# Folding weights between the first landmarks instead of ahead of the first patches

**Profile.** The page is one execution under the profiler, slowest core; times in us unless marked ns, Lnnn a source line. Parts: engine busy times, 40 slices in busy tenths (PEclk is TensorE's granted clock), DMA queues, the critical chain, the costliest instruction groups (busy, mean ns, idle before and its releaser), DMA issues.

```text
span 2500.0 us, 62125 instructions
## 1 busy us (share of the span) xinstructions
PE 2217.7 (89%) x23744; PEld 1692.8 (68%) x23744; DVE 1530.5 (61%) x4075; ACT 1438.8 (58%) x2457; POOL 378.5 (15%) x332
## 2 busy tenths in 40 slices
PE   2756899999999899999999999999999999889986
PEld 2635667777777677777777777777777777667664
DVE  4143577556775577556775577656775567666652
ACT  0031377556665567556775577656675467656664
POOL 0020022111210122101220122101220112110101
PEclk9857999999999999999999999999999999999997
DMA  3302443445344444445444444444445334444441
GB/s 101 98 1 70 133 122 116 121 135 153 120 124 142 132 124 130 126 138 152 122 127 144 122 133 127 138 138 137 125 126 146 107 107 134 122 131 134 146 131 54
DMA packets 196043, 305.50 MB, mean 122 GB/s; under 512 B 19992, under 2 KB 139864, under 8 KB 195400
## 3 DMA queue, kind: packets, MB, share of 16 engines
q1 hardware_dynamic: 195768, 301.64, 41.1%
HBM read 202.78 MB, written 98.79 MB: 121 GB/s over the span
## 4 chain that ended last, share of the span: by engine, by line
PE 71%; ACT 11%; DVE 8%; issue 6%; DMA 3%; SPq 1%; POOL 0%; ACTq 0%; DVEq 0%; POOLq 0%
PE pB L631 11%; PE pA L627 10%; PE pA L500 7%; PE pB L500 7%; PE pS L550 7%; PE pL L647 6%; PE pC L585 4%; PE pL L673 4%; PE pA L505 4%; ACT pt L1026 3%; PE pS L572 3%; ACT r L1026 2%; DMA qd<-qh 1%; ACT L1229 1%; ACT kh L1026 1%
## 5 line engine op out<-in xcount | busy, mean ns | idle before, releaser
L1393 DVE TENSOR_REDUCE mx<-pS 70x4 f32<-70x280 f32 x1024 | 410.4, 441 | 197.9 <-PE pS L550 193.8
L1026 ACT ACTIVATE pt<-pS,lncount 70x560 f32<-70x560 f32 x512 | 369.4, 721 | 179.5 <-PE pS L572 176.7
L1026 ACT ACTIVATE g<-pA,bf1c 128x280 f32<-128x280 f32 x512 | 246.2, 493 | 367.4 <-PE pA L627 366.6
L631 PE MATMUL pB<-g,effn 128*128 128x280 f32 x1024 | 351.1, 434 | 5.1 <-ACT g L1026 3.0
L1405 DVE COPY cxd<-pC 128x140 f32<-128x140 f32 x512 | 154.2, 301 | 286.3 <-PE pC L585 282.4
L627 PE MATMUL pA<-y,effn 128*128 128x280 f32 x1024 | 319.2, 404 | 1.8 <-DVE y L1425 1.5
L550 PEld LDWEIGHTS pS<-ks,qs 127*70 127x70 f16 x4096 | 210.9, 115 | 84.2 <-DVE mx L1393 20.5
L550 PE MATMUL pS<-ks,qs 127*70 127x70 f16 x4096 | 241.5, 201 | 21.9 <-DMA qs<-qd 9.6
L572 PE MATMUL pS<-qs,ks 128*70 128x140 f16 x2048 | 214.8, 227 | 40.4 <-ACT pt L1026 37.0
L572 PEld LDWEIGHTS pS<-qs,ks 128*70 128x70 f16 x2048 | 161.7, 112 | 125.9 <-ACT pt L1026 62.3
L585 PE MATMUL pC<-pt,vtok 128*32 128x70 f32 x8192 | 231.9, 231 | 5.8 <-issue 1.7
(11 more groups left out here) (196 smaller groups left out, 3764.3 us busy)
## 6 DMA issues: line engine op xcount, KB each, us to landing
patches<-x_in SPq DMA_DIRECT2D x48, 784.0 KB, 6.6
sumsd<-cxd SPq DMA_DIRECT2D x64, 560.0 KB, 2.9
effn<-effn_in SPq DMA_DIRECT2D x64, 514.0 KB, 3.6
kd<-kh SPq DMA_DIRECT2D x192, 140.0 KB
qd<-qh SPq DMA_DIRECT2D x192, 140.0 KB
ks<-kd SPq DMA_DIRECT2D x64, 420.0 KB, 4.2
qs<-qd SPq DMA_DIRECT2D x128, 210.0 KB, 3.4
cx<-sumsd SPq DMA_DIRECT2D x64, 280.0 KB
```

The source lines that it names most:

```text
L631: last = mm(pB[:, hf, 0:HC], ef(f, "w2", k * D, (k + 1) * D), halves(g[:, k, :])[:, hf], start=(k == 0), stop=(k == FCH - 1), skip_group_c ...
L1026: return nc.scalar.activation(out_, in_, f, **kw)
L1393: V.tensor_reduce(mx[:, b // 4, 4 * hf:4 * hf + 4, b % 4], pS[0:NT, hf, 0:HC].rearrange("p (h t) -> p h t", h=4), AX, ALU.max)\
```

**Timings so far.**

| what | value |
|---|---|
| time, median of 3 | 2503.01 us (2500.06 to 2505.19) |
| the profiled execution | 2501.83 us |
| its span | 2500.0 us |
| TensorE matmuls busy | 2217.7 us, 89% |
| VectorE busy | 1530.5 us, 61% |
| ScalarE busy | 1438.8 us, 58% |
| GpSimd busy | 378.5 us, 15% |
| mean granted TensorE clock | 0.967 |

**Task.**

```python
tokens = einsum('bpi,hi->bph', patches, W) + b
h = concatenate([concatenate([cls, tokens]) * pos_embed, txt(x_txt)])
h = h + landmark_attention(layernorm(h))     # top 4 of 64 segments, per query
x = layernorm(h)
# each of 8 experts:
ctx = softmax_attention(x) @ Wo.T + bo
x1 = layernorm(x + ctx, g1, be1)
z = gelu(gelu(x1 @ W1.T + bf1) @ W2.T + bf2)
eo = layernorm(x1 + z, g2, be2)
# h + sum over experts of eo * gate (top 2 of 8)
```

**Change tried.** The sixteen parts of the fold move from ahead of unit -2 into unit -1, bodies 2 to 5, four ticks each, ahead of what the landmarks do at that tick. Their sums go to the tiles `pS` and `pC`. The loads for them are issued in unit -2, body 7, behind the patches; the second half of the hidden weights gets tiles of its own. The wait for the fold moves from the first patch to the first expert's key projection. Six large constants are written by GpSimd from the start of the program, with no wait ahead of them, and VectorE waits for the shared tensor only after its own constants.

```diff
             for part in range(3):
                 sp.dma_start(patches[:, part], x_in[0, part]).then_inc(s_patch[part], 16)
-            sp.dma_start(shared[:, :], shared_in).then_inc(s_shared, 16)
+                if part == 0:
+                    sp.dma_start(shared[:, :], shared_in).then_inc(s_shared, 16)
...
-            sp.dma_start(outw[:, 0:E * OW], outw_in).then_inc(s_outw, 16)
...
+            def load_folded():
+                sp.dma_start(outw[:, 0:E * OW], outw_in).then_inc(s_outw, 16)
+                sp.dma_start(g[:, :, :].rearrange("p c n -> p (c n)")[:, 0:4 * (F + 1)], hidw_in[0]).then_inc(s_hidw, 16)
+                for i in range(2):
+                    sp.dma_start(effn[i][:, 0:2 * (F + 1)], hidw_in[1, :, 2 * i * (F + 1):2 * (i + 1) * (F + 1)]).then_inc(s_hidw, 16)
...
+                    if e == 7 and c.static and c.u == -2:
+                        load_folded()
...
             def project_k(c, e):
                 n = c.by(E) + e
+                if c.static and n == 0:
+                    pe.wait_ge(folded_ready, 4)
+                    pe.wait_ge(s_rows, 6)
...
                     at_least(pe, ctx_ready, c.by(UB) + 2 * UB)
-                    if c.static and c.u == -2:
-                        pe.wait_ge(folded_ready, 4)
...
+            def fold(e, part):
+                if e == 2:
+                    if part == 0:
+                        pe.wait_ge(s_outw, 16)
+                    for i in (2 * part, 2 * part + 1):
+                        mm(pS[:, i // 4, (i % 4) * D:(i % 4 + 1) * D], ow(i, "wo"), cc("C"), start=True, stop=True)
+                        last = mm(pC[:, i:i + 1], cc("C"), ow(i, "bo"), start=True, stop=True)
+                elif e == 3:
+                    if part == 0:
+                        pe.wait_ge(folded_ready, 2)
+                    for i in (2 * part, 2 * part + 1):
+                        last = mm(pC[:, E + i:E + i + 1], cwo[:, i, :], ow(i, "bv"), start=True, stop=True)
+                else:
+                    if part == 0:
+                        pe.wait_ge(folded_ready, 3)
+                        pe.wait_ge(s_hidw, 48)
...
+                    for k in range(FCH):
+                        j = 256 + (4 * (e - 4) + part) * FCH + k
+                        last = mm(pC[:, j:j + 1], w[:, at + k * D:at + (k + 1) * D], w[:, at + F:at + F + 1], start=True, stop=True)
...
             def landmarks(c, e, t):
                 lm = c.unit(1)
+                if c.static and c.u == -1 and 2 <= e < 6 and t in (3, 4, 6, 7):
+                    fold(e, (3, 4, 6, 7).index(t))
...
         def _(pool):
+            nc.gpsimd.memset(ks[BAR:KS, :, :, :], ROWK).then_inc(s_rows, 1)
...
+            nc.gpsimd.memset(vtok[0][:, :, :], 1.0).then_inc(s_rows, 1)
...
+            nc.gpsimd.memset(vtok[1][:, :, :], 1.0).then_inc(s_rows, 1)
...
+            nc.gpsimd.memset(qs[0:BAR, :, :, :], 0.0).then_inc(s_rows, 1)
...
+            nc.gpsimd.memset(qs[BAR:KS, :, :, :], ROWK).then_inc(s_rows, 1)
...
+            nc.gpsimd.memset(pt[64:128, :, :], 0.0).then_inc(s_rows, 1)
...
             dve.wait_ge(s_const, 16)
-            dve.wait_ge(s_shared, 48)
...
+            dve.wait_ge(s_shared, 48)
             V.tensor_copy(text_f[:, :], text_i[:, :]).then_inc(s_dve, 1)
...
+                if c.static and c.u == -1 and 2 <= e < 6 and t == 8:
+                    fold(e)
```

More of the change, by code:

```diff
@@ L214, in build @@
         s_out, s_outtext = sem("s_out"), sem("s_outtext")
-        s_init = sem("s_init")
+        s_init, s_rows = sem("s_init"), sem("s_rows")
         s_dve = sem("s_dve")
@@ L718, in lm_weigh @@
                 last.then_inc(ctx_done, 1)
+            def fold(e, part):
[14 more added lines that the diff above has]
+                        pe.wait_ge(s_hidw, 48)
+                    if e == 4:
+                        w, at = g[:, :, :].rearrange("p c n -> p (c n)"), part * (F + 1)
+                    else:
+                        w, at = effn[part // 2], part % 2 * (F + 1)
+                    for k in range(FCH):
+                        j = 256 + (4 * (e - 4) + part) * FCH + k
+                        last = mm(pC[:, j:j + 1], w[:, at + k * D:at + (k + 1) * D], w[:, at + F:at + F + 1], start=True, stop=True)
+                if part == 3 and e != 4:
+                    last.then_inc(folded_done, 1)
             def landmarks(c, e, t):
                 lm = c.unit(1)
+                if c.static and c.u == -1 and 2 <= e < 6 and t in (3, 4, 6, 7):
+                    fold(e, (3, 4, 6, 7).index(t))
                 if lm and e == 0:
@@ L901, in body @@
                 att, nxt, ffn, norm2 = c.expert(e), c.expert(e + 1), c.expert(e - 1), c.expert(e - 2)
+                if c.static and c.u == -1 and e == 0:
+                    pe.wait_ge(s_shared, 48)
+                    pe.wait_ge(s_init, 1)
                 if att:
@@ L993, in _ @@
             pe.wait_ge(s_const, 16)
[L994 to L1011, removed]
             pe.wait_ge(s_tokw, 16)
-            pe.wait_ge(s_shared, 48)
-            pe.wait_ge(s_init, 1)
             def unit(c, bodies):
@@ L1252, in _ @@
         def _(pool):
+            nc.gpsimd.memset(ks[BAR:KS, :, :, :], ROWK).then_inc(s_rows, 1)
+            pool.wait_ge(s_rows, 1)
+            nc.gpsimd.memset(vtok[0][:, :, :], 1.0).then_inc(s_rows, 1)
+            pool.wait_ge(s_rows, 2)
+            nc.gpsimd.memset(vtok[1][:, :, :], 1.0).then_inc(s_rows, 1)
+            pool.wait_ge(s_rows, 3)
+            nc.gpsimd.memset(qs[0:BAR, :, :, :], 0.0).then_inc(s_rows, 1)
+            pool.wait_ge(s_rows, 4)
+            nc.gpsimd.memset(qs[BAR:KS, :, :, :], ROWK).then_inc(s_rows, 1)
+            pool.wait_ge(s_rows, 5)
+            nc.gpsimd.memset(pt[64:128, :, :], 0.0).then_inc(s_rows, 1)
+            pool.wait_ge(s_rows, 6)
             pool.wait_ge(s_init, 1)
@@ L1342, in _ @@
             V.memset(chosen_t[:, :], 0.0).then_inc(s_dve, 1)
-            V.memset(vtok[0][:, :, :], 1.0).then_inc(s_dve, 1)
-            V.memset(vtok[1][:, :, :], 1.0).then_inc(s_dve, 1)
             V.memset(lmv[:, :, :], 0.0).then_inc(s_dve, 1)
             V.memset(gall[:, :, 0:6], 4.0).then_inc(s_dve, 1)
-            V.memset(qs[0:BAR, :, :, :], 0.0).then_inc(s_dve, 1)
-            V.memset(qs[BAR:KS, :, :, :], ROWK).then_inc(s_dve, 1)
-            V.memset(pt[64:128, :, :], 0.0).then_inc(s_dve, 1)
             V.memset(probs_t[64:128, :], 0.0).then_inc(s_dve, 1)
-            V.memset(ks[BAR:KS, :, :, :], ROWK).then_inc(s_dve, 1)
+            dve.wait_ge(s_shared, 48)
             V.tensor_copy(text_f[:, :], text_i[:, :]).then_inc(s_dve, 1)
@@ L1354, in _, with fold @@
             V.tensor_scalar(hA[:, :, T0:NT], bc(sc("txtw")[:, None, :], 1, UB), sc("txtb"), None, ALU.add).then_inc(s_dve, 1)
-            dve.wait_ge(s_dve, 22)
-            V.tensor_scalar(ks[BAR:KS, :, :, :], ks[BAR:KS, :, :, :], cc("I")[BAR:KS, SHIFT:SHIFT + 1], None, ALU.mult).then_inc(s_dve, 1)
-            dve.wait_ge(s_dve, 23)
+            dve.wait_ge(s_dve, 16)
             dve.sem_inc(s_init, 1)
[L1359 to L1368, removed]
+            def fold(e):
+                if e == 2:
+                    dve.wait_ge(folded_done, 1)
+                    V.tensor_copy(cwo[:, :, :].rearrange("p (k e) d -> p k (e d)", k=2), pS[:, :, :]).then_inc(folded_ready, 1)
+                    V.tensor_copy(cbo[:, :], pC[:, 0:E]).then_inc(folded_ready, 1)
+                elif e == 3:
+                    dve.wait_ge(folded_done, 2)
+                    dve.wait_ge(folded_ready, 2)
+                    V.tensor_tensor(cbo[:, :], pC[:, E:2 * E], cbo[:, :], ALU.add).then_inc(folded_ready, 1)
+                elif e == 4:
+                    dve.wait_ge(s_rows, 1)
+                    V.tensor_scalar(ks[BAR:KS, :, :, :], ks[BAR:KS, :, :, :], cc("I")[BAR:KS, SHIFT:SHIFT + 1], None, ALU.mult).then_inc(s_dve, 1)
+                else:
+                    dve.wait_ge(folded_done, 3)
+                    dve.wait_ge(folded_ready, 3)
+                    V.tensor_tensor(bf1c[:, :, :].rearrange("p e c -> p (e c)"), pC[:, 256:256 + E * FCH], hidb[:, :, :].rearrange("p e c -> p (e c)"), ALU.add)\
+                        .then_inc(folded_ready, 1)
             def low_k(c, e):
@@ L1642, in landmarks @@
                         dve.wait_ge(class_counts_ready, c.u + 2)
+                        if c.static and c.u == -1:
+                            dve.wait_ge(s_dve, 17)
                         bar(c, 0, 1)
```

**Effect.** The edit saved 2.4% of the run time.

The kernel takes 2442.5 us (median of 4 executions, 2437.2 to 2443.9), and the kernel before took 2503.1 us on the same chip. The ratio is 0.9755 with a 95% interval of 0.9737 to 0.9773, so 60.6 us are gone. The profiled execution took 2443.9 us, its span 2442.1 us.

A forecast was written before the change was run, and what follows sets the result against it. The prediction took the late first patch at 77 us to bound the kernel, all later work hanging on it. Sum: 2503 - 65 (earlier start) + 15 (folds) + 1 (GpSimd constants) = 2454 us, range 2442 to 2470.

The forecast's parts named there:

- a landing near 12 us: At the start, the first patch needs only its data and the patch weights, and lands near 12 us.
- a lead of 65 us: The whole chain after the first patch matmul moves up by 77 - 12 = 65 us.
- the size of what the folds cost between the landmarks: Folds in sixteen places between the first landmarks, 24 us at full clock, twice that at half, lengthen the chain; 15 us taken.
- the added work lift the clock: Between the first landmarks, more TensorE work should lift the clock part of the time, so 15 us instead of 25 us.
- My lower figure of 6 us: Folds laid into the gaps between the first landmarks lengthen the chain by about 6 us at full clock.
- Where the cost lies: Folds at each second place can hide in a wait such as GpSimd's 2.40 us; behind the others the next matmul is nearly ready.
- The term for GpSimd: Constants on GpSimd take 19 to 51 us, GpSimd is needed first at 44 us: cost 0 to 7 us, 1 taken.
- my slower rival: GpSimd memsets at 4.5 ns each, 104 us in all, hold the first landmarks 60 us: 2523 us; chance of slower 0.02.
- My 23,100 elements: The constants written by GpSimd at the start hold some 23,100 elements per partition.
- the 1 us that I took: Cost taken for GpSimd's constants delaying its first landmark work, out of 0 to 7 us.

**Why the prediction was right on the start and too careful on the folds.**

The main cause of the gain is the earlier start of the patches, and this was foreseen. In the kernel before, the first patch product waited for a chain of loads, constants, folds and a second load, and began at 77.17 us; after the change it waits only for its own load and begins at 11.80 us. All that follows is the same work, so 65.4 us of lead remain 64.7 us when the first embeddings are centred, and 60.6 us of the whole time are gone (2503.1 to 2442.5 us). I had worked out a landing near 12 us and a lead of 65 us.

Neither part does it alone, since each held the start by itself. With the constants on GpSimd but the fold ahead of the patches, the first patch began at 55.61 us, and the kernel took 2478.8 us (ratio 0.9913). With the fold moved and the constants left on VectorE, the first patch began at 11.84 us, but its sum had to wait until VectorE had written the constants, the second half began at 36.81 us, and the kernel took 2458.0 us (ratio 0.9828). The two gains, 22.8 and 43.5 us, add up to more than the 60.6 us of both together: they overlap in the stretch from 20 to 53 us, where the old kernel had both in the way.

The step that was wrong is the size of what the folds cost between the landmarks. I said that they were 24 us of matmuls at full clock, would take twice that at the landmarks' half clock, and that 15 us of it would show. It is 5.6 us by the two traces (the lead falls from 69.0 us ahead of the folds to 63.4 us behind them), and 4.7 us against a run with the folds left out. The reason stands in the durations of the weight loads. One line's rows each (count, ns least/median/most, first and last start), first of the kernel before, where the folds stood ahead:

```profile
L997 PEld LDWEIGHTS pB<-cxd,const x16: 333/333/337, 20.5 to 26.7; 128*128 128x128 f32 x16
...
L647 PEld LDWEIGHTS pL<-patches,tokw x42: 190/190/337, 77.1 to 87.9; 112*128 112x128 f32 x42
L647 PE MATMUL pL<-patches,tokw x42: 379/379/766, 77.2 to 88.1; 112*128 112x256 f32 x42
...
L627 PEld LDWEIGHTS pA<-y,effn x1024: 186/190/338, 304.3 to 2474.3; 128*128 128x128 f32 x171
```

then of the kernel after, where they stand between the landmarks:

```profile
L734 PEld LDWEIGHTS pC<-cxd,const x16: 333/333/333, 62.9 to 72.4; 128*128 128x128 f32 x16
...
L653 PEld LDWEIGHTS pL<-patches,tokw x42: 190/190/337, 11.8 to 22.5; 112*128 112x128 f32 x42
```

The weight loads of the folds take 333 ns in both places. The experts' loads of the same form (L627) take 190 ns in the median, and the first patch loads fall from 337 to 190 ns while they run, with their matmuls from 766 to 379 ns. So the folds ahead of the patches had run at half clock too, although the granted clock is shown as 1.00 for that stretch; the durations contradict it, and I read it as a measurement. The 24 us were already the time at half clock, and nothing was doubled. Nor did the added work lift the clock, as I had assumed for part of the time: from 100 to 150 us it stayed at 0.50, with TensorE busy 36.9 of 50 us. My lower figure of 6 us, which lays exactly these durations into the gaps, was the one to take. The Trainium skill, "TensorE: Matmul & The Clock Gate", section "What's actually happening", says that the engine's default is the throttled 1.2 GHz and that activity releases it. By that rule, the first fold of the kernel before runs at half clock after 20 us in which TensorE did nothing, and the trace agrees, with 333 against 190 ns.

Where the cost lies is mostly as I had laid it out: a part of 1.9 us put into the 2.4 us wait for GpSimd is free (the wait shrinks to 0.57 us, and is 2.37 us without folds), and one of 1.7 us behind it, where the next matmul is nearly ready, pushes that one back by 0.8 us (it starts 2.35 us after the start of the group ahead of it instead of 1.59 us). What I had overlooked is that the length of a part matters: the folds lengthen bodies 2 to 5 by 1.8, 0.0, 1.8 and 2.0 us, and the body that loses nothing has parts of 0.9 to 1.0 us, while those of the others take 1.7 to 1.9 us.

The term for GpSimd was small, and right by luck. I had bounded its memsets between 0.84 ns an element and the 2.2 ns of its tensor operations; 8,960 elements took 7.56 us, which is 0.84 ns, as on VectorE (7.53 us), and no run shows anything near the 4.5 ns of my slower rival. My 23,100 elements were too few, since GpSimd wrote the zeros of `qs` as 8,960 elements where VectorE writes 4,480 words: it is 27,600. All constants were there at 24.6 us and GpSimd's first landmark work came at 43.27 us, so GpSimd made nothing late by its own work. It did so through VectorE: a cast of 0.20 us took 5.05 us and ended at 23.59 us, when GpSimd's memset ended at 23.54 us. The sum of the first patches came behind it, and the second half started 12.6 us after the first instead of 12.0 us. These 0.6 us are what stands in place of the 1 us that I took.

Two more terms were not in the sum, and they go both ways. Between the first centring and the first landmark products the lead grew by 4.3 us, from 64.7 to 69.0 us, because TensorE still had its full clock in the kernel after (granted 1.00 from 40 to 53 us) where it had lost it in the kernel before:

```profile
105.00:119.00 14.00, 12.36 (x65) 10.59 (x65) 3.43 (x7) 1.38 (x2) 2.49 (x2) 0.63 0.30 78
```

As far as the traces show, this was luck: the same projection took 1.14 us in the trace of the kernel after and 2.17 us, with the clock already down, in the four others, the run without folds among them, whose TensorE work is the same up to there. The whole way from the first centring to the second image's products took 23.6 us in the kernel before, 19.3 us in the kernel after, 23.4 us with the constants back on VectorE, and 20.9 us both without folds and with the constants on GpSimd alone, so it doesn't follow the change. And from 1651 us on some 6 us of lead (64.0 to 57.9 us) were lost again in the profiled execution, the slowest of the four; first of the kernel before, then of the kernel after:

```profile
2002.00:2500.00 498.00, 434.11 (x4831) 324.77 (x4831) 296.12 (x731) 312.10 (x513) 69.91 (x57) 0.97 0.41 120
```

```profile
1940.00:2442.00 502.00, 438.24 (x4831) 327.37 (x4831) 295.80 (x730) 312.29 (x512) 69.89 (x57) 0.96 0.40 119
```

The instructions are the same and the granted clock is a little lower. Of the four executions, the fastest (2437.2 us) had a mean granted clock of 0.967 and the other three (2441.3 to 2443.9 us) 0.964. Whether the change makes these dips likelier stays open.

Taken together, the measured 2442.5 us lie at the lower end of the range, which began at 2442 us. With 5.6 us in place of 15 us the sum would have been 2503 - 65 + 6 + 1 = 2445 us.

**What to carry to other kernels.**

Work that only later stages need belongs neither in front of the first load nor simply "somewhere idle": put it into a wait that is at least as long as it is. Here a part of 1.9 us cost nothing in a wait of 2.4 us, one of 1.7 us cost 0.8 us where the next matmul was nearly ready, and parts of 0.9 to 1.0 us cost nothing at either place, so the length of a part counted as well as its place. When two things hold a start one after the other, move both, and don't add up their single gains. Before scaling a duration by the clock, check in the rows of one instruction form which clock it was measured at; here a granted clock of 1.00 was shown for a stretch whose weight loads took the time of half clock.

**What the hardware showed that I had not expected.**

VectorE's casts and small operations on one tensor and a scalar waited for a memset of GpSimd to end, while VectorE's own memsets ran beside it undisturbed (1.02 us for 1,152 elements, as in the kernel before). The cast of the segments took 1.57 us beside GpSimd and 0.20 us with GpSimd idle; with the fold ahead of the patches it took 2.78 us and ended with the memset; the cast of the text took 5.05 us beside it and 0.20 us without; the scalar operation on 40 columns of `hA` took 4.85 us beside it and 0.24 us without. The Trainium skill, "SBUF — State Buffer", section "SBUF: two separate sides", calls the port pair that the two engines share an exclusive lock: whichever of a VectorE operation that needs it and a GpSimd operation starts first holds it for the whole instruction, and the other fully blocks. The ends of these casts agree, at 23.59 us against 23.54 us for the memset. So here a long memset on GpSimd wasn't free for VectorE, although the two wrote different tiles.

GpSimd's memset was as fast as VectorE's for f32 and for f16 of 32 partitions (0.84 to 0.92 ns an element), against 2.2 ns for its operations on two tensors; only the zeros of `qs`, which VectorE wrote as 4,480 words in 3.79 us, took GpSimd twice that, 7.57 us for 8,960 elements.
